# Mamba stage of a two-block kernel: silu from ScalarE's table in batches of four units, channels convolved in place

**Profile.** The page is one execution under the profiler, slowest core; times in us unless marked ns, Lnnn a source line. Parts: engine busy times, 40 slices in busy tenths (PEclk is TensorE's granted clock), DMA queues, the critical chain, the costliest instruction groups (busy, mean ns, idle before and its releaser), DMA issues. The chain is left out here.

```text
span 1971.4 us, 36498 instructions
## 1 busy us (share of the span) xinstructions
PE 1592.8 (81%) x10526; PEld 1321.7 (67%) x10527; DVE 1349.8 (68%) x3003; ACT 862.5 (44%) x1912; POOL 1051.5 (53%) x1184
## 2 busy tenths in 40 slices
PE   5889954799999999999988889944998378559882
PEld 3569941577777777777775569943887256448772
DVE  4535557799999999999955545476465367664545
ACT  2213325556555556555532223213665257345551
POOL 2136632577776777777751136626442664167772
PEclk9999955899999999999997999956999589769996
DMA  7001130000000000000005001150221151001114
GB/s 230 1 22 38 42 91 28 1 2 2 3 2 2 2 3 2 2 3 2 2 1 187 0 25 41 40 182 21 62 61 47 38 136 37 17 22 51 49 49 147
DMA packets 73321, 83.65 MB, mean 42 GB/s; under 512 B 28848, under 2 KB 45520, under 8 KB 73184
## 3 DMA queue, kind: packets, MB, share of 16 engines
q1 hardware_dynamic: 59200, 53.56, 8.9%
q0 software_dynamic: 13856, 28.40, 5.4%
q10 hardware_dynamic: 128, 0.02, 0.0%
HBM read 54.93 MB, written 24.90 MB: 40 GB/s over the span
## 5 line engine op out<-in xcount | busy, mean ns | idle before, releaser
L811 POOL DMA_INDIRECT rows_in<-xn_rows,slot_token x188 | 197.8, 1052 | 116.8 <-PE ps L842 65.2
L1800 DVE SCALAR_TENSOR_TENSOR cv<-ps,cw,cv 128x1021 f32<-128x1021 f32 (+2 forms) x192 | 245.0, 1276 | 8.7 <-ACT cv L1696 6.1
L866 PE MATMUL ps<-w,inner_slot 128*128 x1760 | 238.7, 279 | 11.2 <-DVE y L957 7.8
L854 PE MATMUL ps<-gT,w_slot 128*128 128x128 f32 x1760 | 244.7, 283 | 2.4 <-ACT gT L888 1.7
L866 PEld LDWEIGHTS ps<-w,inner_slot 128*128 128x128 f32 x1760 | 213.7, 192 | 21.8 <-issue 19.7
L854 PEld LDWEIGHTS ps<-gT,w_slot 128*128 128x128 f32 x1760 | 219.3, 196 | 13.4 <-issue 5.3
L817 POOL DMA_INDIRECT y_rows<-y,slot_row x149 | 146.2, 981 | 116.5 <-DVE y L951 90.2
L1998 POOL TENSOR_TENSOR y<-t,sz 128x256 f32<-128x256 f32 x128 | 94.8, 740 | 186.5 <-DVE t L1844 178.7
L934 DVE TENSOR_TENSOR hb<-ps,b 128x512 f32<-128x512 f32 x142 | 98.2, 692 | 135.8 <-PE ps L854 135.1
L1577 PE MATMUL ps<-xnT,win 128*128 128x512 f32 x256 | 129.6, 632 | 28.3 <-DVE cv L1800 24.8
L1624 PE MATMUL ps<-XB,LM 128*128 128x64 f32 x1024 | 142.5, 262 | 0.0
(11 more groups left out here) (297 smaller groups left out, 4109.2 us busy)
## 6 DMA issues: line engine op xcount, KB each, us to landing
w<-in_L_ffn_W SPq DMA_DIRECT2D x6, 2048.0 KB, 11.0
xn_rows<-xn SPq DMA_DIRECT2D x24, 256.0 KB, 3.5
xn<-y_rows SPq DMA_DIRECT2D x24, 256.0 KB, 5.2
y_rows<-y SPq DMA_DIRECT2D x71, 64.0 KB, 1.5
rows_in<-xn_rows,slot_token POOLq DMA_INDIRECT x220, 2.7
y_rows<-y,slot_row POOLq DMA_INDIRECT x149, 2.3
right<-rows SPq DMA_DIRECT2D x128, 3.0 KB
xn_rows<-rows SPq DMA_DIRECT2D x8, 256.0 KB, 2.0
```

The source lines that it names most:

```text
L811: nc.gpsimd.indirect_dma_start(k.rows_in[:, q, :], None, k.xn_rows[:, :], bass.IndirectOffsetOnAxis(ap=k.slot_token[:, s:s + 1], axis=0)). ...
L854: ins = nc.tensor.matmul(h1[:, u, b * P:(b + 1) * P], w[:, b * P:(b + 1) * P], k.gT[:, r, :], start=True, stop=True)
L866: ins = nc.tensor.matmul(py[:, q % 2, :], k.inner_slot[:, q % RING, b * P:(b + 1) * P], w_dn[:, ds(e * (FB * D) + b * D, D)], start=(b == ...
L1800: inc(V.scalar_tensor_tensor(out, piece(n)[:, 0:SEQ - back], m.cw[:, c, i:i + 1], out, ALU.mult, ALU.add), tap_done if i < 2 else a["conv"])
```

**Starting point.**

| what | us |
|---|---|
| median of 3 runs | 1973.98 (1972.68 to 1978.42) |
| profiled execution, its own time | 1973.25 |
| its span | 1971.4 |
| Mamba stage, unit steps and start, in the span | 289 to 1045.6 |
| busy over the span: PE, DVE, ACT, POOL | 1592.8, 1349.8, 862.5, 1051.5 |

**Computes.**

```python
zxbcdt = x @ in_w
z = zxbcdt[..., :D_INNER]
xBC = zxbcdt[..., D_INNER:D_INNER + CONV_DIM]
dt = jax.nn.softplus(zxbcdt[..., -NHEADS:] + dt_bias)
xp = jnp.pad(xBC, ((0, 0), (D_CONV - 1, 0), (0, 0)))
xBC = sum((xp[:, k:k + T, :] * conv_w[:, k] for k in range(D_CONV))) + conv_b
xBC = jax.nn.silu(xBC)
xs = xBC[..., :D_INNER].reshape(B, T, NHEADS, HEADDIM)
...
y = _ssd(xs * dt[..., None], dt * A, Bm, Cm)
y = y + D_skip[None, None, :, None] * xs
y = y.reshape(B, T, D_INNER)
y = y * jax.nn.silu(z)
y = y * jax.lax.rsqrt(jnp.mean(y * y, -1, keepdims=True) + 1e-05) * norm_w
return y @ out_w
```

**Modification.** Both silus (of the convolved channels and of z) come from ACT's Silu table. Halved weights, tanh, the addition of 1, POOL's product and DVE's z gate go, with the buffers cv and th: a piece is started, tapped and gated in place in its channels. Silu and exp are in different table sets, so silus are gathered: every fourth step (`batch_of`) ACT does one silu over two pieces (128x2048) and the z of four units. PE makes z in pairs of units into one bank (`z_pair`); ACT copies the first pair out (`keep_z`) and gates both pairs in the batch. Leads grow: units are opened two steps ahead, z six, and a piece is projected sixteen steps ahead of its own place instead of thirteen. XB has four buffers, L three, past two. The exponent product stands first in PE's step. C gets its own half bank beside S (bankC); state and t1 wait for those two products (`products`) and no more for y. DVE makes the matrices of the next unit ahead of the state, and all three taps stand in a chain at the end of an odd step and the head of an even one. The loop starts at step -4 instead of -1.

```diff
-    OPEN, ZLEAD, CLOSE = 1, 4, 6
-    PIECE = 13
+    OPEN, EXPONENT, MASK, CLOSE = 2, 2, 2, 6
+    PIECE, SILUS, ZLEAD = 16, 8, 6
...
-    cv, th = S("cv", [P, 2, SEQ]), S("th", [P, SEQ])
...
-    XB, LM, Xw = S("XB", [P, 2, ZW + P]), S("LM", [P, 4, MH * P]), S("Xw", [P, 2, ZW])
-    L, M = LM[:, 0:2, :], LM[:, 2:4, :]
+    XB, LM, Xw = S("XB", [P, 4, ZW + P]), S("LM", [P, 5, MH * P]), S("Xw", [P, 2, ZW])
+    L, M = LM[:, 0:3, :], LM[:, 3:5, :]
...
-    past = S("past", [P, P])
+    past = S("past", [P, 2, P])
...
+    bankS, bankC = bankS[:, 0:ZW], bankS[:, ZW:2 * ZW]
...
+    def pair_of(t):
+        return (t + ZLEAD) // 2 if (t + ZLEAD) % 2 == 0 and 0 <= t + ZLEAD < NU else None
+    def batch_of(t):
+        return (t + SILUS) // GRP if (t + SILUS) % GRP == 0 and 0 <= t + SILUS < NU + GRP else None
...
+            def z_pair(i):
+                _, e, _, tile = unit(2 * i)
+                if i % 2:
+                    wait(pe, z_kept, i // 2 + 1)
+                else:
+                    wait(pe, z_silu, i)
+                for side in range(2):
+                    ins = nc.tensor.matmul(bankZ[:, side * ZW:(side + 1) * ZW],
+                                           k.xnT[:, (tile + side) * P:(tile + side + 1) * P], m.win[:, e, 0:ZW],
+                                           start=True, stop=True)
+                inc(ins, z)
...
-                    wait(pe, a["silu"], pas * NB + 4)
+                    wait(pe, piece_silu, (pas + 1) * NB // 2)
...
+            def exponent(u):
                 wait(pe, b["L"], u)
...
                 wait(pe, b["state"], u)
-                inc(nc.tensor.matmul(bankS[:, 0:ZW], XB[:, r, ZW:ZW + P], Xw[:, r, :], start=True, stop=True), b["s"])
+                wait(pe, b["t1"], u)
+                nc.tensor.matmul(bankS, XB[:, x, ZW:ZW + P], Xw[:, r, :], start=True, stop=True)
+                inc(nc.tensor.matmul(bankC, channels(pas, 3)[:, cols], state[:, e, :], start=True, stop=True), b["products"])
                 wait(pe, b["t2"], u)
-                nc.tensor.matmul(bankY[:, ZW:2 * ZW], channels(pas, 3)[:, cols], state[:, e, :], start=True, stop=True)
...
-                    z_unit(t + ZLEAD)
+                if ok(t + EXPONENT):
+                    exponent(t + EXPONENT)
                 if ok(t + OPEN):
                     open_unit(t + OPEN)
                 if ok(t - CLOSE):
                     turn_unit(t - CLOSE)
+                if pair_of(t) is not None:
+                    z_pair(pair_of(t))
                 if ok(t):
                     mix_unit(t)
...
+                pas, blk = divmod(n, NB)
...
-                inc(A.activation(cv[:, n % 2, :], piece(n), ACT.Identity, scale=m.cw[:, c, TAPS - 1:TAPS],
+                wait(act, b["y"], (pas - 2) * NJ)
+                inc(A.activation(channels(pas, blk), piece(n), ACT.Identity, scale=m.cw[:, c, TAPS - 1:TAPS],
                                  bias=m.cb[:, c:c + 1]), a["started"])
...
-            def early_gate(n):
-                tanh_piece(n)
-                wait(act, a["tanh"], n + 1)
...
-            def open_unit(u):
-                r = u % 2
+            def kept(i):
+                return sz[:, 2 * i % 8:2 * i % 8 + 2, :].rearrange("p a n -> p (a n)")
+            def keep_z(i):
+                wait(act, z, i + 1)
+                wait(act, b["y2"], 2 * i - 6)
+                inc(A.copy(kept(i), bankZ), z_kept)
+            def silu_pieces(n):
+                pas, half = divmod(n, 2)
+                wait(act, a["conv"], 2 * n + 2)
+                if pas % 3 == 2:
+                    both = third[:, 2 * half:2 * half + 2, :]
+                else:
+                    both = xbc[:, pas % 3, 2 * half:2 * half + 2, :]
+                inc(A.activation(both, both, ACT.Silu), piece_silu)
+            def silu_z(i):
+                wait(act, z_kept, i // 2 + 1)
+                inc(A.activation(kept(i), kept(i), ACT.Silu), z_silu)
+                wait(act, z, i + 2)
+                wait(act, b["y2"], 2 * i - 4)
+                inc(A.activation(kept(i + 1), bankZ, ACT.Silu), z_silu)
+            def silus(n):
+                if 2 * n < NP * NB:
+                    silu_pieces(n)
+                if n > 0:
+                    silu_z(2 * n - 2)
+            def copy_x(u):
                 wait(act, b["x_turned"], u + 1)
-                wait(act, b["y"], u - 1)
-                inc(A.copy(XB[:, r, :], bankX[:, 0:ZW + P]), b["XB"])
+                wait(act, b["y"], u - 3)
+                inc(A.copy(XB[:, u % 4, :], bankX[:, 0:ZW + P]), b["XB"])
...
+            def exponential(u):
                 wait(act, b["exponent"], u + 1)
-                wait(act, b["M"], u - 1)
-                inc(A.activation(L[:, r, :], bankL, ACT.Exp), b["L"])
+                wait(act, b["M"], u - 2)
+                inc(A.activation(L[:, u % 3, :], bankL, ACT.Exp), b["L"])
...
             for t in steps:
+                if ok(t + OPEN):
+                    copy_x(t + OPEN)
+                if ok(t + EXPONENT):
+                    exponential(t + EXPONENT)
+                if ok(t - CLOSE):
+                    close_unit(t - CLOSE)
                 if piece_of(t, 1) is not None:
                     begin(piece_of(t, 1))
-                if ok(t + ZLEAD):
-                    z_unit(t + ZLEAD)
-                if ok(t + OPEN):
-                    open_unit(t + OPEN)
-                if ok(t - CLOSE):
-                    close_unit(t - CLOSE)
-                if piece_of(t, 2) is not None:
-                    tanh_piece(piece_of(t, 2))
                 if ok(t - 1):
                     square(t - 1)
+                if pair_of(t) is not None and pair_of(t) % 2 == 0:
+                    keep_z(pair_of(t))
+                if batch_of(t) is not None:
+                    silus(batch_of(t))
         @block.vector
...
-                out = cv[:, n % 2, back:SEQ]
+                out = channels(n // NB, blk)[:, back:SEQ]
...
-            def twice_sigmoid(n):
-                wait(dve, a["tanh"], n + 1)
-                inc(V.tensor_scalar(th[:, :], th[:, :], 1.0, None, ALU.add), a["sigmoid"])
-            def gate(u):
-                wait(dve, b["z_tanh"], u + 1)
-                inc(V.scalar_tensor_tensor(sz[:, u % 8, :], sz[:, u % 8, :], 1.0, bankZ[:, 0:ZW], ALU.add, ALU.mult),
-                    b["z_gate"])
...
-                wait(dve, b["M"], u)
-                inc(V.tensor_tensor(past[:, :], bankCB, m.tri[:, :], ALU.mult), b["masked"])
+                wait(dve, b["M"], u - 1)
+                inc(V.tensor_tensor(past[:, u % 2, :], bankCB, m.tri[:, :], ALU.mult), b["masked"])
...
-                wait(dve, b["s"], u + 1)
+                wait(dve, b["products"], u + 1)
                 wait(dve, b["carried"], u + 1)
-                wait(dve, b["y"], u + 1)
-                inc(V.tensor_tensor(state[:, e, :], bankS[:, 0:ZW], carried[:, u % 2, :], ALU.add), b["state"])
+                inc(V.tensor_tensor(state[:, e, :], bankS, carried[:, u % 2, :], ALU.add), b["state"])
...
+                wait(dve, b["products"], u + 1)
                 wait(dve, b["t2"], u)
-                inc(V.tensor_tensor(heads(t1[:, :]), heads(bankY[:, ZW:2 * ZW]), bcast(m.ea[:, c:c + MH], 2, HD), ALU.mult),
-                    t1_done)
+                inc(V.tensor_tensor(heads(t1[:, :]), heads(bankC), bcast(m.ea[:, c:c + MH], 2, HD), ALU.mult), b["t1"])
...
                     tap(piece_of(t, 2), 2)
-                if ok(t + ZLEAD):
-                    gate(t + ZLEAD)
-                if ok(t + OPEN):
-                    mask(t + OPEN)
-                    matrices(t + OPEN)
-                if piece_of(t, 1) is not None:
-                    tap(piece_of(t, 1), 0)
+                if ok(t + 1):
+                    matrices(t + 1)
                 if ok(t):
                     next_state(t)
+                if ok(t):
                     decayed(t)
+                if ok(t + MASK):
+                    mask(t + MASK)
                 if ok(t):
                     summed(t)
                 if ok(t - CLOSE):
                     add(t - CLOSE)
                 if piece_of(t, 1) is not None:
+                    tap(piece_of(t, 1), 0)
+                if piece_of(t, 1) is not None:
                     tap(piece_of(t, 1), 1)
-                if piece_of(t, 2) is not None:
-                    twice_sigmoid(piece_of(t, 2))
...
-            def silu_piece(n):
-                pas, blk = divmod(n, NB)
-                wait(pool, a["sigmoid"], n + 1)
-                wait(pool, b["y"], (pas - 2) * NJ)
-                inc(G.tensor_tensor(channels(pas, blk), th[:, :], cv[:, n % 2, :], ALU.mult), a["silu"])
...
+                wait(pool, b["products"], u - 1)
+                inc(G.tensor_tensor(heads(Xw[:, r, :]), heads(XB[:, u % 4, 0:ZW]), bcast(m.wst[:, c:c + MH], 2, HD), ALU.mult),
...
+                wait(pool, z_silu, u // 2 + 1)
...
+                if ok(t + 1):
+                    weigh(t + 1)
```

(8 more changed lines are left out.)

80 lines of the change are left out of this document (27 added, 53 removed).

**After the run.** Faster: a run takes 1.5% less time than it did.

The changed kernel takes 1945.14 us (median; 1942.9 to 1947.93), the kernel before, beside it, 1974.98 (1972.68 to 1978.42). The ratio is 0.985, 95% interval 0.983 to 0.987. The forecast was 1948. The profiled execution has a span of 1941.1, where that of before had 1971.4: 30.3 less.

What follows compares the result with a forecast made beforehand. DVE was taken as today's bound, PE after the change: 9.86 + 0.15 + 0.5/2 = 10.26 per pair. Minus 20 in the middle and minus 6 in the tail gave 1947, with rounding 1948; range 1926 to 1974.

Steps and rivals of the forecast that it cites:

- What bounds the kernel before: Flat middle: DVE is the bound at 96.5% busy, PE close behind; the change takes 2.01 per pair off DVE.
- DVE's 8.26 per pair: DVE's remaining load per pair of units after the change, 10.27 less 2.01, well under PE's 9.86.
- PE's floor of 9.86: PE's own program per pair, two steps and one projection without waits; as a rival, floor reached: 1922 to 1930, chance 0.2.
- The ring's 0.15 per pair: Loop of taps, DVE and POOL per pair, 9.8 long against PE's 9.86; jitter between them costs 0.15 over the floor.
- The stall at a batch: PE waits 0.5 per four units before the out product, for ACT's yT queued behind the table load.
- the start of the piece: ACT's start in the odd step, queued behind the load: at 11 instead of 9.5, wanted by DVE's first tap at 10.8.
- exp's bank: Late exp behind a batch, done at 9.5; PE's next exponent product wants it only at 10.4, so covered.
- ACT's prices: ACT's work per four units: 14.5 plus two table loads at 1.28, 17.1 of PE's 19.7; silu priced like tanh and exp.
- the rival of 2024: Table switches on ACT cost twice their row, stall 3.1 per four units: plus 51, 2024; chance 0.08.
- The tail: Units 110 to 127: 75, before 80.7; batches with pieces cost 1.8 each, the last 0.4.
- The start: Before unit 3: taps of piece 5 begin some 9 earlier, but unit 3 still begins at 375, with 3 either way.
- the new wait: Rival: the ring of taps, DVE and POOL takes 0.69 over PE's floor, pair at 10.5: 1960 to 1968, chance 0.17.

Runs made afterwards that it cites:

- e7: Kernel before without DVE's two gate steps (addition of 1 to tanh, z gate), orders kept, output incomplete: 1970.58 us beside 1980.15, period 21.23 per four units.
- e4: Changed kernel plus a dummy 0.9 us memset on DVE once per pair, behind the matrices of the odd step: 1947.12 us, period 20.43 per four units.
- e9: Kernel before with both edits: DVE's two gate steps removed, and a piece's first tap behind the addition to x: 1994.82 us, 22.08 per four units.
- e8: Kernel before with one DVE order changed, a piece's first tap behind the addition to x instead of ahead of the state: 2012.13 us, 22.24 per four units.
- e2: Changed kernel with tanh in place of silu, so the batches' 64 table loads go (output not the reference's): 1921.99 us, period 19.77 per four units.
- e10: Changed kernel, ACT's yT and piece start ahead of exp, PE's exponent product behind the z pair in one step of four: 1926.26 us, period 19.91.
- e3: Changed kernel plus a dummy 0.9 us memset on DVE once per pair, ahead of the first tap: 1999.63 us, period 22.27 per four units.
- e1: Changed kernel with ACT copying yT ahead of exp in every step: 1942.78 us, period 20.44 per four units.
- e12: Changed kernel with ACT's yT copy and start of a piece both ahead of exp, PE's exponent product unmoved: 1955.79 us, period 20.90 per four units.
- e11: Changed kernel plus an unused POOL product of a piece's size once per pair, behind the odd step's gate of y: 1941.98 us, period 20.43.
- e5: Changed kernel with one wait put back, DVE's state waiting for the whole of y: 1978.7 us, period 21.36 per four units.

**Why the prediction came out, step by step.**

**What bounds the kernel before** was wrong. I read 96.5% busy as "DVE is the bound" and let the gain follow from 2.01 of relief. e7 gives the relief without the orders, and the period moves by 0.03; e4 gives DVE its load back, and nothing moves. What I had in the rows and did not follow back was the wait at 608.99, for the addition, which is the end of the chain told under e7. (I called it the difference between 10.64 and 9.86; that is 0.78, and the row has 0.56 of it.) The one place where relief counted is the row of taps when it is late: e9 against e8, 22.08 against 22.24. DVE's 8.26 per pair came out at 8.7 (339.09 of 400), since the matrices take 930 ns and not 784 (below), and nothing came of that either.

**PE's floor of 9.86** was right, and carried the forecast. e2 shows it reached with 19.77 for 19.72, and e10 comes to 19.91. The number of the forecast came out because it was built up from the floor, not down from DVE's load. That the changed orders would let PE come near the floor I had taken from DVE's relief, the wrong reason; in this the forecast was lucky.

**The ring's 0.15 per pair** was too much. The pair without a batch takes 9.96, 0.10 over the floor. But with the loads gone (e2) both pairs take 9.88, so the ring alone costs some 0.02, and most of the 0.10 comes from the batch as well: PE's wait for yT delays the out product and with it the addition and the taps of the next piece. e3 shows the part addition, taps, projection tight to the full length of a dummy. I gave the ring's slack the cover "POOL's products beside the addition and the matrices". In the trace POOL's carry ends 1.15 behind DVE's matrices once a pair. e4 shows that DVE's time there is free, not that the carry is off the path; no run moved the carry.

**The stall at a batch**, 0.5 per four units for yT, was right in place, releaser and size: yT done 9.87 behind the head of the step, forecast 9.85; 0.37 in the row, 0.51 over the pair. The second late one, the start of the piece, was hidden behind the first, as e1 showed. The third, exp's bank, I had called covered (10.4 against 9.5); it is, in the changed kernel, and e12 uncovers it. The middle's sum, 20.52 forecast, is 20.43, and here two errors cancel: ring and stall were to cost 0.30 and 0.50 over PE's floor, and by e2 the loads cost 0.66 and all else 0.05.

**ACT's prices** held, by form (count | busy us, mean ns | idle ahead), flat middle of the changed kernel:

```profile
L1738 ACT ACT_TABLE_LOAD x20 | 25.7, 1283 | 0.3
...
L1762 ACT ACT_TABLE_LOAD x20 | 25.7, 1283 | 0.4
...
L1738 ACT ACTIVATE xbc<-xbc 128x2048 f32<-128x2048 f32 x12 | 22.9, 1911 | 0.1
...
L1743 ACT ACTIVATE sz<-sz 128x512 f32<-128x512 f32 x20 | 12.3, 613 | 0.0
```

A silu over 2048 elements is 1.91, forecast 1.9 (its terms, 1.06 and 0.23 for each 256 elements more, add up to 2.0). A load is 1.28 with next to no idle time around it, there and back alike, so the rival of 2024 never came up; the Trainium skill's 2.66 ("ScalarE: Activation LUTs", What ACT_TABLE_LOAD costs) is twice the mean of the 40 loads in these rows. The expected share of "near 85%" was a slip: the 17.1 of durations per four units are 84% of 20.43, but neighbouring activations overlap by about a tenth each, and busy time is 73%.

**The tail** came out at 74.5 for 75 by errors that cancel. Steps without z take 3.63 to 3.8, not the 4.07 that I gave all of them. Against that stood a wait of 1.33 for the mask in the step of unit 112, behind the last taps, which I had not foreseen, and a step of 8.02 at unit 117, where a step with a z pair and no projection takes 4.50: 1.8 had been forecast for the batch, and 3.5 came, 1.62 of it in the row below and 1.7 by the clock.

**The start** is 2.4 later than before, where I had forecast no change, within the 3 that I gave it. The taps of piece 5 begin at 338.88, 11.5 earlier than before (forecast 9). PE then waits for the taps of pieces 6, 7 and 8 (3.69, 1.09 and 1.10). **POOL** is below 60%, and its relief is worth nothing (e11).

Of the rivals, the sum of the new wait was off: its own terms (562, a tail of 75 to 78) give minus 10 to minus 13, so 1960 to 1963 and not 1968.

What stays open: which part of the gain each order gives starting from the kernel before. e7 shows that DVE's relief alone gives nothing, e4 and e11 that load put back on DVE and POOL costs nothing where it was put. e5 shows that the release of the state is needed with the new orders, e8 and e9 that the row of taps is not enough and harms by itself. The z pair's place behind the turn, the exponent product's lead of two, the deeper buffers and the mask behind t1 were not tried alone.

**What to carry to other kernels.**

A busy share near 100% does not make an engine the bound: look for the one wait of the engine that ought to be the bound, follow it back through the queues, and ask of each instruction on the way whether it could stand elsewhere; the same 0.9 us cost 0 in one place of DVE's list and 0.92 in another. When a long item (here two table loads and three silus) goes onto an in-order queue, list everything that is queued behind it and who waits for each; moving one waiter ahead only shows the next, and moving two of three made it worse. Price such a change from the floor of the engine that will bind, since that number survives a wrong story about what binds today.

**What the runs showed of the hardware.**

**The clock after a wait.** In the tail of the changed kernel PE is idle for 1.62, and the products right behind it are slow. PE in order of time there:

```profile
959.04 0.73 PE L1658 MATMUL ps<-wout,yT 128*128 128x128 f32 x4 [1.62 <-ACT yT L1774]
...
959.59 0.61 PE L1621 MATMUL ps<-right,left 128*128 128x512 bf16 x1
```

The windows view of that stretch and the next, with the columns of above (the clock stands third from the end):

```profile
959.00:962.50 3.50, 3.46 (x15) 3.18 (x16) 0.95 (x2) 1.59 (x6) 1.03 (x2) 0.59 0.00 0
962.50:966.50 4.00, 3.95 (x28) 3.74 (x28) 1.91 (x6) 1.03 (x4) 0.48 (x1) 0.94 0.00 0
```

The granted clock is 0.59 there, so the lower of the two levels (1.2 GHz) for most of the stretch, and 0.94 in the next. From the exponent product to the first product of the mix PE needs 3.52 there, where it needs 1.85 at 635.37 at full clock: 1.7 of the 8.02 are the clock's. This wait of 1.6 cost twice its length. A wait of 1.33 at 937.38 in the same tail, the longest other one there, left the granted clock at 1.00 in the 7.6 behind it.

**Matrices beside POOL.** The matrices (both inputs in SBUF) average 784 ns in the earlier trace rows and 930 in the changed kernel, for the same work:

```profile
L1854 DVE SCALAR_TENSOR_TENSOR LM<-LM,past 128x512 f32<-128x512 f32 x78 | 72.5, 930 | 0.0
```

POOL in order of time at one of them:

```profile
651.58 0.74 POOL L2015 TENSOR_TENSOR y<-t,sz 128x256 f32<-128x256 f32 x1 [4.12 <-DVE t L1874]
...
652.27 1.06 POOL L2000 TENSOR_TENSOR Xw<-XB,wst 128x256 f32<-128x256 f32 x1
```

and DVE there, with the matrices of the step ahead:

```profile
649.63 0.68 DVE L1854 SCALAR_TENSOR_TENSOR LM<-LM,past 128x512 f32<-128x512 f32 x1
...
651.68 1.18 DVE L1854 SCALAR_TENSOR_TENSOR LM<-LM,past 128x512 f32<-128x512 f32 x1
```

With POOL idle the matrices take 0.68, beside a POOL product 1.18, and Xw takes 1.06 for the 0.61 that it takes at 646.28, beside DVE's taps. The taps, with one input in PSUM, take 1.28 beside POOL or not, also in e11. The Trainium skill (GPSIMD Engine Reference, Specifications) has POOL's way to SBUF shared with DVE, and contended by DVE instructions with two SBUF inputs. The trace agrees.
